# Weight tiles loaded in halves, and the element-wise passes taken one tile at a time

**Trace summary.** One profiled execution on the slowest core, in us unless ns is written; L12 is line 12 of the kernel. 1 busy time (PEld: TensorE's weight loads), 2 busy tenths in 40 slices (PEclk: granted clock), 3 DMA queues, 4 the chain that ended last, 5 costly groups with the idle time before them and its releaser, 6 DMA issues.

```text
span 3488.2 us, 27033 instructions; the slowest of 8 cores (3456.5 to 3488.2 us)
## 1 busy us (share of the span) xinstructions
PE 2374.5 (68%) x10016; PEld 971.1 (28%) x10204; DVE 562.4 (16%) x1243; ACT 544.5 (16%) x1001; POOL 436.2 (13%) x521
## 2 busy tenths in 40 slices
PE   2577753787813999279952799349962699539990
PEld 0133311333300343034410244124420244114440
DVE  0400025000033100430022300340012400250003
ACT  3100021000022111201113011201112111211110
POOL 0000021000031000400022000400013000210004
PEclk7689875989855999579975799669985699759995
DMA  6398932788732343013424243014325134103332
GB/s 171 66 200 199 203 78 50 167 194 203 182 118 100 119 142 112 25 63 127 147 101 154 77 148 137 13 46 141 137 96 196 51 137 149 38 25 125 137 112 97
DMA packets 81888, 417.10 MB, mean 120 GB/s; under 512 B 7648, under 2 KB 7776, under 8 KB 40544
## 3 DMA queue, kind: packets, MB, share of 16 engines
q0 software_dynamic: 37472, 279.04, 29.9%
q1 hardware_dynamic: 27648, 102.77, 7.6%
q10 hardware_dynamic: 16640, 33.56, 2.9%
HBM read 383.98 MB, written 102.76 MB: 140 GB/s over the span
## 4 chain that ended last, share of the span: by engine, by line
PE 48%; DMA 23%; DVE 14%; issue 6%; POOL 5%; ACT 3%; DVEq 0%; another core or an unknown queue 0%; POOLq 0%; ACTq 0%; SPq 0%
PE P L538 21%; PE P L344 20%; DMA out<-ost 6%; DMA wsc<-wb 5%; DMA wb<-wF 5%; DMA wb<-wA 5%; DMA xt<-xT 3%; POOL xt L379 3%; POOL ost L570 2%; PE ps_sq L310 1%; DVE ybf L269 1%; DVE ybf L426 1%; DVE ybf L428 1%; DVE ybf L271 1%; DVE ybf L564 1%
## 5 line engine op out<-in xcount | busy, mean ns | idle before, releaser
L344 PE MATMUL P<-u,wb 128*128 128x512 bf16 x4004 | 962.7, 395 | 163.5 <-DVE u L274 75.3
L538 PE MATMUL P<-u,wb 128*128 128x512 bf16 x4012 | 932.9, 389 | 80.8 <-DMA wb<-wF 65.5
L344 PEld LDWEIGHTS P<-u,wb 128*128 128x128 bf16 x4096 | 404.2, 100 | 715.9 <-issue 279.2
L538 PEld LDWEIGHTS P<-u,wb 128*128 128x128 bf16 x4096 | 404.6, 100 | 597.4 <-issue 149.2
L328 ACT CAST zb<-P 128x512 bf16<-128x512 f32 x256 | 150.0, 586 | 2025.9 <-PE P L349 782.3
L184 DVE TENSOR_SCALAR row_zm<-ps_sq 1x512 f32<-1x512 f32 x8 | 5.4, 679 | 2170.8 <-PE ps_sqq L316 2170.8
L301 POOL DMA_DIRECT2D wb<-wsc x192 | 102.0, 531 | 1695.2 <-PE P L349 836.5
L242 PE MATMUL ps_sq<-xbf,ones 128*1 128x512 bf16 x128 | 58.5, 554 | 354.3 <-ACT sq L234 354.3
L570 POOL TENSOR_TENSOR ost<-ybf,xt 128x512 f32<-128x512 bf16 x128 | 149.8, 1170 | 335.2 <-DVE ybf L567 335.2
L379 POOL TENSOR_TENSOR xt<-xt,ybf 128x512 f32<-128x512 f32 x128 | 147.8, 1173 | 210.8 <-DVE ybf L375 205.3
L396 PE MATMUL ps_sqq<-sq,ones 128*1 128x512 bf16 x64 | 37.4, 585 | 195.4 <-ACT sq L389 195.4
(11 more groups left out here) (93 smaller groups left out, 1127.4 us busy)
## 6 DMA issues: line engine op xcount, KB each, us to landing
wb<-wsc POOLq DMA_DIRECT2D x192, 1056.0 KB, 5.2
wsc<-wb SPq DMA_DIRECT2D x64, 1056.0 KB, 7.0
wb<-wA POOLq DMA_DIRECT2D x32, 1056.0 KB, 11.2
wb<-wF POOLq DMA_DIRECT2D x32, 1056.0 KB, 11.2
xt<-xT ACTq DMA_DIRECT2D x16, 2048.0 KB, 10.1
out<-ost SPq DMA_DIRECT2D x128, 256.0 KB, 2.7
aTs<-aT POOLq DMA_DIRECT2D x1, 1024.0 KB, 14.7
bTs<-bT POOLq DMA_DIRECT2D x1, 1024.0 KB, 20.9
```

The source lines that it names most:

```text
L344: t_run(lambda t, oc=oc, k=k: t.matmul(P[oc % 2][:], wb[oc % 2][:, k * 128:(k + 1) * 128], u[:, k * C:(k + 1) * C], start=(k == 0), stop=F ...
L538: t_run(lambda t, oc=oc, k=k: t.matmul(P[oc % 2][:], wb[oc % 2][:, k * 128:(k + 1) * 128], u[:, k * C:(k + 1) * C], start=(k == 0), stop=F ...
```

**Timings so far.**

| What | Value |
|---|---|
| measured time, two runs | 3505.17 and 3676.03 us |
| time of the profiled execution | 3489.69 us |
| its span, slowest core (all cores) | 3488.2 us (3456.5 to 3488.2) |
| mean granted TensorE clock, all cores | 0.814 to 0.817 |
| busy share: TensorE, VectorE, ScalarE, GpSimd | 68%, 16%, 16%, 13% |
| chain that ended last: PE, DMA, DVE, POOL | 48%, 23%, 14%, 5% |
| DMA share, first chunk's first matrix (170 to 440 us) | 0.90 |
| DMA share, second chunk's first matrix (1180 to 1340 us) | 0.41 |

**Reference program.**

```python
def _layernorm(x, axis=-1, eps=1e-5):
    m = jnp.mean(x, axis=axis, keepdims=True)
    v = jnp.var(x, axis=axis, keepdims=True)
    return (x - m) / jnp.sqrt(v + eps)
...
# attn: x @ weight.T + bias
    return jnp.einsum('bsi,oi->bso', x, weight) + bias
...
# ffn: base layer plus the chosen experts' low-rank terms
    h = jnp.einsum('td,erd->ter', xf, lora_A)
    lora_out = jnp.einsum('ter,eor,te->to', h, lora_B, w) * SCALING
    base = x @ W_base.T + b_base
...
    x = x + _layernorm(attn(_layernorm(x)))
    x = x + _layernorm(ffn(_layernorm(x)))
```

**Patch.** Each weight buffer becomes two: 16 matmuls' weights (2,048 columns) in the one and the remaining 2,176 columns in the other. Each half has its own load, its own semaphore and, in the first chunk, its own store. TensorE waits for the first half ahead of the group and for the second half ahead of the group's 17th matmul. The three passes on VectorE that took tiles in pairs (sub, sub, mul, mul) take them singly (sub, mul), and a buffer is waited for by itself, two tiles back.

```diff
-                    emit("G", lambda g, mat=mat, oc=oc, par=par: g.dma_start(
-                        wb[par][:], wdram[mat][oc]).then_inc(s_w[par], 16))
-                    cnt["w"][par] += 16
-                    wait("Y", s_w[par], cnt["w"][par])
-                    emit("Y", lambda y, mat=mat, oc=oc, par=par: y.dma_start(
-                        wsc[mat, oc], wb[par][:]).then_inc(s_wsc[par], 16))
-                    cnt["wsc"][par] += 16
+                    for h in (0, 1):
+                        a, b = hsl[h]
+                        emit("G", lambda g, mat=mat, oc=oc, hbuf=hb[h], h=h, a=a, b=b,
+                             par=par: g.dma_start(hbuf[:], wdram[mat][oc][:, a:b])
+                             .then_inc(s_w[par][h], 16))
+                        cnt["w"][par][h] += 16
+                        wait("Y", s_w[par][h], cnt["w"][par][h])
+                        emit("Y", lambda y, mat=mat, oc=oc, hbuf=hb[h], a=a, b=b:
+                             y.dma_start(wsc[mat, oc][:, a:b], hbuf[:])
+                             .then_inc(s_wsc[par], 16))
+                        cnt["wsc"][par] += 16
...
-                wait("T", s_w[sidx % 2], 16 * (sidx // 2 + 1))
+                wait("T", s_w[sidx % 2][0], 16 * (sidx // 2 + 1))
...
+                    if k == 16:
+                        wait("T", s_w[sidx % 2][1], 16 * (sidx // 2 + 1))
+                    wt = (wbA[oc % 2][:, k * 128:(k + 1) * 128] if k < 16 else
+                          wbB[oc % 2][:, (k - 16) * 128:(k - 15) * 128])
...
-            for kp in range(0, KT, 2):
-                if kp >= 2:
-                    wait("V", s_gc, c3k[kp - 1])
-                v_inc(lambda v, kp=kp: v.tensor_sub(yb[0][:],
-                                                    zb[:, kp * C:(kp + 1) * C], mbc_bf[:]))
-                r2 = v_inc(lambda v, kp=kp: v.tensor_sub(
-                    yb[1][:], zb[:, (kp + 1) * C:(kp + 2) * C], mbc_bf[:]))
-                wait("V", s_v, r2)
-                vc0 = v_inc(lambda v: v.tensor_mul(yb[0][:], yb[0][:], ibc_bf[:]))
-                vc1 = v_inc(lambda v: v.tensor_mul(yb[1][:], yb[1][:], ibc_bf[:]))
-                for k, vc in ((kp, vc0), (kp + 1, vc1)):
-                    wait("G", s_v, vc)
-                    c3k[k] = g_inc(lambda g, k=k: g.tensor_add(
-                        xt[:, k * C:(k + 1) * C], xt[:, k * C:(k + 1) * C],
-                        yb[k % 2][:]))
+            yb = [ybf0, ybf1]
+            for k in range(KT):
+                if k >= 2:
+                    wait("V", s_gc, c3k[k - 2])
+                r = v_inc(lambda v, k=k: v.tensor_sub(yb[k % 2][:],
+                                                      zb[:, k * C:(k + 1) * C], mbc_bf[:]))
+                wait("V", s_v, r)
+                vc = v_inc(lambda v, k=k: v.tensor_mul(yb[k % 2][:], yb[k % 2][:],
+                                                       ibc_bf[:]))
+                wait("G", s_v, vc)
+                c3k[k] = g_inc(lambda g, k=k: g.tensor_add(
+                    xt[:, k * C:(k + 1) * C], xt[:, k * C:(k + 1) * C], yb[k % 2][:]))
...
# both passes that make u (lines 266 and 423 of the kernel before), alike:
+            for k in range(KT):
+                if k >= 2:
+                    wait("V", s_v, uk[k - 2])
+                r = v_inc(lambda v, k=k: v.tensor_sub(yb[k % 2][:],
+                                                      xt[:, k * C:(k + 1) * C], mbc_bf[:]))
+                wait("V", s_v, r)
+                uk[k] = v_inc(lambda v, k=k: v.tensor_mul(u[:, k * C:(k + 1) * C],
+                                                          yb[k % 2][:], ibc_bf[:]))
```

More of the change, by code:

```diff
@@ L39, in build_nc @@
     cnt = {"t": 0, "v": 0, "s": 0, "g": 0, "gc": 0,
-           "x": [0, 0, 0, 0], "w": [0, 0], "o": [0, 0], "wsc": [0, 0]}
+           "x": [0, 0, 0, 0], "w": [[0, 0], [0, 0]], "o": [0, 0], "wsc": [0, 0]}
     def emit(e, fn):
@@ L52, in build_nc @@
         zb = _es.enter_context(nc.sbuf_tensor("zb", [128, OC * C], BF16))
-        wb0 = _es.enter_context(nc.sbuf_tensor("wb0", [128, D + 128], BF16))
-        wb1 = _es.enter_context(nc.sbuf_tensor("wb1", [128, D + 128], BF16))
+        wbh0 = _es.enter_context(nc.sbuf_tensor("wbh0", [128, 2048], BF16))
+        wbh1 = _es.enter_context(nc.sbuf_tensor("wbh1", [128, 2176], BF16))
+        wbh2 = _es.enter_context(nc.sbuf_tensor("wbh2", [128, 2048], BF16))
+        wbh3 = _es.enter_context(nc.sbuf_tensor("wbh3", [128, 2176], BF16))
         aTs = _es.enter_context(nc.sbuf_tensor("aTs", [128, D], BF16))
@@ L114, in build_nc @@
         s_w1 = _es.enter_context(nc.semaphore("s_w1"))
+        s_w2 = _es.enter_context(nc.semaphore("s_w2"))
+        s_w3 = _es.enter_context(nc.semaphore("s_w3"))
         s_o0 = _es.enter_context(nc.semaphore("s_o0"))
@@ L121, in build_nc @@
         P = [P0, P1]
-        wb = [wb0, wb1]
+        wbA = [wbh0, wbh2]
+        wbB = [wbh1, wbh3]
         xbf = [xbf0, xbf1, xbf2, xbf3]
@@ L127, in build_nc @@
         s_x = [s_x0, s_x1, s_x2, s_x3]
-        s_w = [s_w0, s_w1]
+        s_w = [[s_w0, s_w1], [s_w2, s_w3]]
         s_o = [s_o0, s_o1]
@@ L265, in build_nc @@
             yb = [ybf0, ybf1]
-            for kp in range(0, KT, 2):
-                if kp >= 2:
-                    wait("V", s_v, uk[kp - 1])
-                v_inc(lambda v, kp=kp: v.tensor_sub(yb[0][:],
-                                                    xt[:, kp * C:(kp + 1) * C], mbc_bf[:]))
-                r2 = v_inc(lambda v, kp=kp: v.tensor_sub(
-                    yb[1][:], xt[:, (kp + 1) * C:(kp + 2) * C], mbc_bf[:]))
-                wait("V", s_v, r2)
[L274 to L277, removed]
+            for k in range(KT):
[6 more added lines that the diff above has]
+                                                          yb[k % 2][:], ibc_bf[:]))
             vv_u_done = cnt["v"]
@@ L286, in emit_wload @@
                 par = sidx % 2
+                hb = [wbA[par], wbB[par]]
+                hsl = [(0, 2048), (2048, 4224)]
                 if sidx < 64:
@@ L300, in emit_wload @@
                         wait("G", s_wsc[1], cnt["wsc"][1])
-                    emit("G", lambda g, mat=mat, oc=oc, par=par: g.dma_start(
-                        wb[par][:], wsc[mat, oc]).then_inc(s_w[par], 16))
-                    cnt["w"][par] += 16
+                    for h in (0, 1):
+                        a, b = hsl[h]
+                        emit("G", lambda g, mat=mat, oc=oc, hbuf=hb[h], a=a, b=b,
+                             par=par, h=h: g.dma_start(hbuf[:], wsc[mat, oc][:, a:b])
+                             .then_inc(s_w[par][h], 16))
+                        cnt["w"][par][h] += 16
             def emit_zstats_batch(po_hi):
@@ L343, in build_nc @@
                         wait("T", s_v, uk[k])
[L344 to L347, removed]
+                    if k == 16:
+                        wait("T", s_w[sidx % 2][1], 16 * (sidx // 2 + 1))
+                    wt = (wbA[oc % 2][:, k * 128:(k + 1) * 128] if k < 16 else
+                          wbB[oc % 2][:, (k - 16) * 128:(k - 15) * 128])
+                    t_run(lambda t, oc=oc, k=k, wt=wt: t.matmul(
+                        P[oc % 2][:], wt, u[:, k * C:(k + 1) * C],
+                        start=(k == 0), stop=False))
                 tv_group_end[sidx] = t_inc(
                     lambda t, oc=oc: t.matmul(P[oc % 2][:],
-                                              wb[oc % 2][:, KT * 128:(KT + 1) * 128],
+                                              wbB[oc % 2][:, 16 * 128:17 * 128],
                                               onestile[:], start=False, stop=True))
```

**Effect.** Faster: a run takes 1.9% less time than it did.

The changed kernel takes 3417.5 us (median of 11 runs); the kernel before, run beside it, 3497.74 us (10 runs). The ratio is 0.981, with a 95% interval of 0.978 to 0.984.

A forecast was written before the change was run, and what follows sets the result against it. The add to xt was taken to set the path in each chunk, and transfers to bound the first chunk's weights. 3490 - 89 + 13 - 30 + 8 gave about 3392 us, rounded up to 3400 us, between 3345 and 3470 us.

The forecast's parts named there:

- The add to xt: Pass adding the first layer's result to xt, four chunks: singly taken tiles let VectorE and GpSimd overlap, 249 to 160 us.
- a buffer's cycle: In the add to xt: 0.49 + 0.52 + 1.17 us and three hand-overs of about 0.1 us, 2.5 us, so 1.25 us a tile.
- The first chunk: Weight loads and stores, bound by transfers: halves let the store begin earlier, 5% of about 690 us, 30 us saved.
- the last tenth: First chunk: the share beyond the weight queues' 66.1% and 24.0% of DMA time; half of it taken as closed.
- The passes that make u: Two passes losing their pairing: 0.05 us more for each of 256 tiles, 13 us lost, all on the path.
- The dependent step: In the passes making u: about 0.1 us, paid once a pair before and once a tile after.
- The wait inside a group: Later chunks, where loads hide behind TensorE: the mid-group wait may cost 256 times 0.03 us, 8 us.
- The strongest way to the other side: Halved packets keep fixed time: 64 first loads and stores, 3 us more each, 192 us, near 3610 us; slower by over 2%: 0.05.

**Why the prediction was right in the whole and wrong in its terms.**

The kernel became 1.9% faster (ratio 0.981, 0.978 to 0.984), from two causes of the same size. The one is 34.9 us in the four passes that add to xt: a pair's subtractions and multiplies no longer all stand between two adds, so that GpSimd's idle time ahead of its adds fell from 210.8 us to 167.8 us, while the adds grew from 147.8 us to 153.8 us. The other is 35.3 us in the first chunk's two matmul stages, since TensorE and the write-back start on the first half of a weight tile. Each part alone shows it: with the passes alone changed the kernel took 0.9899 of the time before, with the halves alone 0.9885. The time, 3417.5 us, lay in the forecast range of 3345 to 3470 us, above the sum of 3392 us. Most of the chance (0.73) was put on a gain of over 2%; the interval has 2% inside, so whether it was over 2% stays open.

**The add to xt was to save 89 us; it saved 34.9 us.** This is the step that failed: the length of a buffer's cycle with both engines at work. The place and the mechanism were right: 247 us of pairs in which the two engines took turns, and VectorE's wait for GpSimd went from 134.1 us to 2.2 us. The size was taken from the last pass (the one that stores the output), with VectorE's 0.49 and 0.52 us said to be those of "both engines busy". They are means of two kinds of operations. The durations there, in the kernel before (ns, min/median/max):

```profile
L564 DVE TENSOR_TENSOR ybf<-zb,mbc_bf x128: 418/425/1332, 970.8 to 3483.0; 128x512 bf16<-128x512 bf16 x128
...
L567 DVE TENSOR_TENSOR ybf<-ybf,ibc_bf x128: 424/425/1199, 971.3 to 3483.5; 128x512 bf16<-128x512 bf16 x128
```

The median is 0.425 us, because in that pass GpSimd's add starts only when VectorE is done with the tile, and VectorE then mostly waits for a store. The few that meet an add take up to 1.33 and 1.20 us. One such meeting, from the last pass of the kernel before (core 3), was there to be read ahead of the change; the add starts inside the subtraction and takes 1.38 us, and the multiply starts inside the add and takes 1.20 us:

```profile
990.51 0.42 DVE L564 TENSOR_TENSOR ybf<-zb,mbc_bf 128x512 bf16<-128x512 bf16 x1
990.57 1.38 POOL L570 TENSOR_TENSOR ost<-ybf,xt 128x512 f32<-128x512 bf16 x1 [5.74 <-DVE ybf L567]
...
991.04 1.20 DVE L567 TENSOR_TENSOR ybf<-ybf,ibc_bf 128x512 bf16<-128x512 bf16 x1
```

In the changed add to xt nearly every multiply meets an add; its median is 1.19 us, and a tile costs 1.62 us, not 1.25 us. The multiply starts inside an add of 1.20 us and ends 0.28 us after it, wherever in the add it started: it waits for the add, rather than sharing with it. With the mean and the inverse deviation read from PSUM, in float32, in place of their bf16 copies in SBUF, it does not wait: both operations took 0.69 us, stretched by nothing, the add 1.15 us, and the four passes 191.6 us in place of 211.8 us, although each operation is longer than 0.43 us. That run changed the rows' place and their type together, and does not tell which of the two counts. The kernel with this took 3399 and 3406 us.

The Trainium skill, page SBUF — State Buffer, section Who interferes with whom, says that a VectorE instruction with two SBUF inputs contends with a GpSimd instruction that reads SBUF; its section Summary: rules for kernel authors says that the second to issue is blocked until the first is done. The trace agrees: the multiply takes 1.19 us beside the add with two SBUF inputs, with its end 0.28 us behind the add's, and 0.69 us with one.

**The first chunk was to save 30 us; it saved 35.3 us.** The bound held: transfers took 90% of the DMA engines' time before and 94% after, so there was little to close. That half of the last tenth would be closed was a guess, and 5% of 690 us is 34.5 us, not 30 us, so that the nearness of the number is luck in part. The mechanism was half told: the prediction named the earlier store alone. With the earlier store alone, the first chunk's stages took 711.8 us, with TensorE's earlier start alone 699.0 us, with both 680.9 us, with neither 720.6 us. Ahead of a load the end of the matmul group was what came last in most cases before (19 of 28 waits), which suggests that the earlier store pays mainly behind the earlier start. The early start's gain is larger than the 10 to 21 us by which the cores of one execution differ; the 8.8 us of the earlier store alone are not.

**The passes that make u, the normalised x, were to lose 13 us; they lost 2.6 us.** The dependent step, an operation on VectorE that waits for the one just ahead of it, was counted once a pair before, from the multiply's row. The pair's first subtraction also waits for the multiply just ahead of it, so the paired form had two such steps for two tiles, as the single form has. The row of that subtraction in the kernel before shows it: of 34.5 us idle time 28.2 us are the wait for the broadcast rows, and the other 6.3 us are as much as the 6.7 us ahead of the multiply; together 13.0 us, where the changed kernel's multiply has 13.4 us idle ahead of it for the same tiles:

```profile
L269 DVE TENSOR_TENSOR ybf<-xt,mbc_bf 128x512 bf16<-128x512 f32 x64 | 44.3, 693 | 34.5 <-ACT ibc_bf L210 28.2
```

**The wait inside a group was to cost 8 us in the later chunks; those stages became 6.7 us shorter.** The 0.03 us a group came from no row, and the later chunks have 192 groups, not 256. Whatever the wait costs is less than what comes back. In the kernels in which TensorE starts on the first half these six stages took 1595 to 1598 us, in the others 1600 to 1603 us. That points to the early start, and does not show it: with TensorE waiting for both halves, single cores lay between 1595 and 1613 us.

**The strongest way to the other side**, that halved packets keep a whole one's fixed time, did not come: a MB on the loading queue cost 2.4% of the window both before and after, and 2.3 to 2.6% in the other kernels with halves; with halves but neither early start nor early store the first chunk's stages took 720.6 us, within 5 us of before.

So the sum was saved by errors that fell both ways: 54 us too much from the add to xt, against 5 us too little from the first chunk, 10 us too much cost for u, and 15 us too much cost in the later chunks (8 us forecast, 6.7 us gained). That the time came out within 1% of the forecast is luck.

**What to carry to other kernels.**

When two engines are to overlap, take their durations from rows in which they already overlap in time; a mean over a pass in which they alternate, or meet only now and then, says nothing of it. The minimum and median beside the mean, and two lines of the timeline, tell which of the two it is. If VectorE reads two bf16 tiles in SBUF beside a GpSimd add, as here, count on taking turns; a broadcast row that is in PSUM anyway can be read from there, and a longer operation that does not wait may win. Where a load waits for a reader and for a store, shortening one of them pays only as far as the other lets it.

**What the hardware showed that I had not expected.**

VectorE's 128x512 bf16 multiply went from 0.43 us to a median of 1.19 us beside a GpSimd add of 1.20 us, while the add itself went only from 1.15 us to 1.20 us. The wait goes both ways, and the engine that starts second pays: an add that starts while 0.19 us of a VectorE operation with two SBUF inputs are left takes 1.20 us, one that starts with 0.42 us left takes 1.43 us, and either ends 1.01 us after that operation's end. With a row in PSUM the add took 1.15 us although 0.46 us of the subtraction were left. Independent operations of this size follow each other on VectorE at 0.34 us (1401.63 to 1401.97 in the timeline before), although one takes 0.42 us by its record, and a dependent one at 0.52 us (1401.11 to 1401.63).
